# The first chunk of a gated scan on one core: other order of taps, VectorE's normalisation, more products, fewer loads, shorter warm-up

### What does this kernel compute?

```python
xr, gate = jnp.split(x @ W_in.T, 2, axis=-1)
xr = xr + t_emb[:, None, :]
xc = silu(conv4_depthwise_causal(xr, W_conv) + b_conv)
xn = (xc - mu) / jnp.sqrt(var + 1e-05) * ln_g + ln_b
Bm, Cm, dt = jnp.split(xn @ W_xproj.T, 3, axis=-1)
dt = jnp.tanh(dt @ W_dt.T + b_dt) * 0.01
Ad = 1.0 + dt * -jnp.tanh(A_log)
Bd = Bm * jnp.minimum(norm(xn), 1.0)
h = jnp.clip(h * ad[:, :, None] + bd[:, :, None] * xt[:, None, :], -10.0, 10.0)   # 512 steps
yt = jnp.einsum('bd,bdh->bh', ct, h)
out = x + ((y + D * xn) * silu(gate)) @ W_out.T
```

### What does the change do?

In chunk 0 only, unless said otherwise. The weights of the gate lie in a tile of their own; the identity matrix comes with the other constants in one load. The warm-up of TensorE is three matrix products of 512 columns in place of four (each is two instructions). The convolution goes from tap 3 to tap 0, tap 3 starts after the first of the three copies of the projected signal, and VectorE makes the diagonals of taps 3 and 2, ScalarE those of 1 and 0. The normalised tile is made by VectorE, from the mean and the reciprocal root directly. The step size is turned out ahead of the other coefficients. The product of step 0 signals for itself, and steps 1 to 3 for themselves together; steps 4 to 7 are also products, made in two pairs from a second set of weights (`w1`), and aren't loaded and scaled any more. In the preparation of chunk 1 the transposes go to another PSUM bank and some calls stand in another order.

```diff
...
@@ -74,7 +75,8 @@
         xs_dram = nc.dram_tensor("xn_scratch", (NCH, 128, DI), F32, kind="Internal").ap()
-        win = sb("win", [128, KT, 2 * DI])
+        win = sb("win", [128, KT, DI])
+        wgate = sb("wgate", [128, KT, DI])
         cols = sb("cols", [128, COLS])
         rows = sb("rows", [NB, (TAPS + 2) * DI + 128])
         diag = sb("diag", [128, TAPS, MT, 128])
...
@@ -211,10 +217,9 @@
         s_out = [sem(f"s_out{j}") for j in range(2)]
-        first = [(cols[:, :], d["cols"]), (ident[:, :], d["ident"])]
         consts = [(wx[:, :, :], d["w_xp"]), (wxdt[:, :], d["w_xdt"]), (wdt[:, :], d["w_dt"])]
-        later = [(win[:, :, DI:2 * DI], d["w_in"][:, :, DI:2 * DI]), (wout[:, :, :], d["w_out"])]
-        FIRST, CONST, LATER = (16 * len(group) for group in (first, consts, later))
+        later = [(wgate[:, :, :], d["w_gate"]), (wout[:, :, :], d["w_out"])]
+        FIRST, CONST, LATER = 16, 16 * len(consts), 16 * len(later)
         READY = (s_first, FIRST)
@@ -250,10 +255,11 @@
             def load_xv(i, k):
                 j = k % 2
-                for s in range(DIRECT, T):
+                begin = DIRECT if from_chunk(i, k, 1) else 2 * DIRECT
+                for s in range(begin, T):
                     stored, read = ready_values(sp, turn(i, k, 16, 16), num(i, k, T, s + 1 - 2 * T))
                     sp.wait_ge(*READY)
-                    if s == DIRECT:
+                    if s == begin:
                         sp.wait_ge(s_scr[j], stored)
                     if from_chunk(i, k, 2):
                         sp.wait_ge(s_pre[1], read)
@@ -290,9 +296,8 @@
                         store_out(i, k - 1)
             load_xt(0, 0)
-            sp.dma_start(win[:, :, 0:DI], d["w_in"][:, :, 0:DI]).then_inc(s_win, 16)
-            for dst, src in first:
-                sp.dma_start(dst, src).then_inc(s_first, 16)
+            sp.dma_start(win[:, :, :], d["w_in"]).then_inc(s_win, 16)
+            sp.dma_start(cols[:, :], d["cols"]).then_inc(s_first, 16)
             sp.dma_start(rows[:, :], d["rows"]).then_inc(s_rows, 16)
             load_xt(0, 1)
             for dst, src in consts:
@@ -338,22 +343,32 @@
                 if n == 0:
                     pe.wait_ge(s_xr, num(i, k, 1, 1))
-                    if from_chunk(i, k, 1):
-                        pe.wait_ge(s_xc, num(i, k))
+                    pe.wait_ge(s_xc, num(i, k))
                 for m in range(MT):
                     pe.matmul(pc[:, 128 * m:128 * m + 128], xr[k % 2][:, m, 32 * n:32 * n + 128], diag[:, n, m, :],
                               start=(n == 0 and m == 0), stop=False)
                 if n == TAPS - 1:
-                    if from_chunk(i, k, 1):
-                        mm = pe.matmul(pc[:, :], psel[:, :], parts[:, :], start=False, stop=True)
+                    pe.matmul(pc[:, :], psel[:, :], parts[:, :], start=False, stop=True).then_inc(s_cv, 1)
+
+            def first_conv():
+
+                pe.wait_ge(s_xrm, 1)
+                for n in (3, 2, 1, 0):
+                    if n >= 2:
+                        pe.wait_ge(s_diag, MT * (4 - n))
                     else:
-                        pe.wait_ge(s_bias, 5)
-                        mm = pe.matmul(pc[:, :], bsel, bias[:, :], start=False, stop=True)
-                    mm.then_inc(s_cv, 1)
+                        pe.wait_ge(s_diaga, MT * (2 - n))
+                    if n == 2:
+                        pe.wait_ge(s_xr, 1)
+                    for m in range(MT):
+                        pe.matmul(pc[:, 128 * m:128 * m + 128], xr[0][:, m, 32 * n:32 * n + 128], diag[:, n, m, :],
+                                  start=(n == 3 and m == 0), stop=False)
+                pe.wait_ge(s_bias, 5)
...
             def row_coef(i, k):
                 pe.wait_ge(s_zx, num(i, k, 1, 1))
-                for n, kind in enumerate((0, 2)):
-                    pe.matmul(pv[1][:, BLK + T * n:BLK + T * n + T], zx[:, kind, :, :].rearrange("p s b -> p (s b)"),
-                              tsel, start=True, stop=True)
+                to = pv[1] if from_chunk(i, k, 1) else pv[2]
+                pe.matmul(to[:, BLK + T:BLK + 2 * T], zx[:, 2, :, :].rearrange("p s b -> p (s b)"),
+                          tsel, start=True, stop=True).then_inc(s_dt, 1)
+                pe.matmul(pv[1][:, BLK:BLK + T], zx[:, 0, :, :].rearrange("p s b -> p (s b)"), tsel, start=True, stop=True)
                 mm = pe.transpose(pv[1][:, TURNED], zx[:, 1, :, :].rearrange("p s b -> p (s b)"), ident[:, :])
                 mm.then_inc(s_blk, 1)
...
+
+                pe.wait_ge(s_w0, 1)
+                pe.wait_ge(s_xn, 1)
+                pe.matmul(pv[0][:, :], w0[0:32, :], xn[0][0:32, :], start=True, stop=True,
+                          tile_position=(0, 0)).then_inc(s_va, 1)
+                pe.wait_ge(s_bc, 1)
+                pe.wait_ge(s_cw, 1)
+                for q in range(1, DIRECT):
+                    mm = pe.matmul(pv[q][:, :], w0[32 * q:32 * q + 32, :], xn[0][32 * q:32 * q + 32, :],
+                                   start=True, stop=True, tile_position=(32 * q, 0))
+                mm.then_inc(s_v0, 1)
+
+            def second_products(q):
+
+                pe.wait_ge(s_w1, 1)
+                pe.wait_ge(s_pre[1], q + 2)
+                for j in range(q, q + 2):
+                    pe.matmul(pv[j][:, :], w1[32 * j:32 * j + 32, :], xn[0][32 * j:32 * j + 32, :], start=True, stop=True,
+                              tile_position=(32 * j, 0)).then_inc(s_v, 1)
...
@@ -514,16 +555,12 @@
                     window(i, k, 4 if fixed is None else 2 * fixed + k)
             pe.wait_ge(s_zero, 1)
-            for n in range(4):
+            for n in range(3):
                 pe.matmul(py[1][:, :], h[:, 7, 0:128], h[:, 7, :], start=True, stop=True)
             pe.wait_ge(s_win, 16)
             project(0, 0)
-            for n in range(TAPS):
-                if n < 2:
-                    pe.wait_ge(s_diag, MT * (n + 1))
-                else:
-                    pe.wait_ge(s_diaga, MT * (n - 1))
-                conv(0, 0, n)
+            pe.wait_ge(s_first, FIRST)
+            first_conv()
             project(0, 1)
             pe.wait_ge(s_const, CONST)
             for m in range(MT):
@@ -540,21 +577,24 @@
             pe.wait_ge(s_parts, 96)
             pe.wait_ge(s_zero, 4)
             conv(0, 1, 3)
-            step_products(0, 0)
+            first_products()
             pe.wait_ge(s_dd, 1)
             skip(0, 0)
+            second_products(0)
             project(0, 2)
-            turn_xhat(0, 1, pv[0])
+            turn_xhat(0, 1, py[1])
+            second_products(2)
             y_group(0, 0, 0)
-            turn_back(0, 1, pv[0])
+            conv(0, 2, 0)
+            turn_back(0, 1, py[1])
             token_coef(0, 1)
-            for n in range(TAPS):
+            for n in range(1, TAPS):
                 conv(0, 2, n)
+            y_group(0, 0, 1)
             row_coef(0, 1)
-            y_group(0, 0, 1)
-            y_group(0, 0, 2)
             pe.wait_ge(s_later, LATER)
             gate(0, 0, 3)
+            y_group(0, 0, 2)
             step_products(0, 1)
             project(0, 3)
             window(0, 1, 1)
@@ -578,12 +618,18 @@
                 half = slice(256 * e, 256 * e + 256)
                 if s == 0 and e == 0:
                     dve.wait_ge(s_ad, num(i, k, 1, 1))
-                    dve.wait_ge(s_v0, num(i, k, 1, 1))
+                    if from_chunk(i, k, 1):
+                        dve.wait_ge(s_v0, num(i, k, 1, 1))
+                    else:
+                        dve.wait_ge(s_va, 1)
+                if s == 1 and e == 0 and not from_chunk(i, k, 1):
+                    dve.wait_ge(s_v0, 1)
                 if s >= 1 or from_chunk(i, k, 1):
                     dve.wait_ge(s_h[e], num(i, k, T, s))
                 if s >= DIRECT and e == 0:
                     dve.wait_ge(s_v, num(i, k, COPIED, s - DIRECT + 1))
-                v = pv[s] if s < DIRECT else xv[k % 2][:, s - DIRECT, :]
+                direct = DIRECT if from_chunk(i, k, 1) else 2 * DIRECT
+                v = pv[s % DIRECT] if s < direct else xv[k % 2][:, s - DIRECT, :]
                 dve.scalar_tensor_tensor(out=pre[:, half], in0=h[:, (s - 1) % 8, half], scalar=ad[k % 2][:, s:s + 1],
                                          in1=v[:, half], op0=ALU.mult, op1=ALU.add).then_inc(s_pre[e], 1)
@@ -620,7 +666,7 @@
             dve.memset(parts[:, :], 0.0)
             dve.memset(psel[:, :], 0.0).then_inc(s_zero, 1)
             dve.wait_ge(s_first, FIRST)
-            for n in range(2):
+            for n in (3, 2):
                 for m in range(MT):
                     dve.tensor_scalar(diag[:, n, m, :], ident[:, :], tapcol[:, n, m:m + 1], None, ALU.mult
                                       ).then_inc(s_diag, 1)
@@ -648,6 +694,10 @@
             for m in range(MT):
```

(101 more changed lines are left out.)

### What did one profiled run look like?

How to read it: one execution, slowest core, us unless ns; L and a number is a source line. 1 busy time by engine, 2 the same in 40 slices (tenths; PEclk the granted TensorE clock), 3 DMA queues, 4 the chain that set the end, 5 groups by cost and what they waited for, 6 DMA issues and landing times.

```text
span 665.4 us, 16647 instructions
## 1 busy us (share of the span) xinstructions
PE 626.5 (94%) x4443; PEld 419.9 (63%) x4443; DVE 643.6 (97%) x2114; ACT 544.9 (82%) x1378; POOL 126.0 (19%) x197
## 2 busy tenths in 40 slices
PE   8889999999999999999999999999999999999767
PEld 5756676666676666667666667666667666666433
DVE  6499999999999999999999999999999999999996
ACT  3689988888988888888888888888898888888751
POOL 0122202212211212211212220221221121222100
PEclk9999999999999999999999999999999999999989
DMA  5387778867778877678976776887667986777880
GB/s 148 92 209 217 202 194 214 212 177 185 182 178 213 214 185 191 177 182 210 213 195 173 189 181 193 213 205 194 182 178 172 216 226 168 195 191 174 191 210 13
DMA packets 75065, 124.04 MB, mean 186 GB/s; under 512 B 8544, under 2 KB 21112, under 8 KB 75016
## 3 DMA queue, kind: packets, MB, share of 16 engines
q1 hardware_dynamic: 75024, 123.62, 73.3%
HBM read 110.97 MB, written 12.58 MB: 186 GB/s over the span
## 4 chain that ended last, share of the span: by engine, by line
DVE 77%; issue 8%; PE 7%; ACT 4%; DMA 3%; SPq 0%; POOL 0%; ACTq 0%; DVEq 0%; POOLq 0%
DVE pre L587 50%; DVE h L595 25%; DVE yg L603 3%; ACT xv L778 2%; DMA xv<-xn_scratch 2%; PE pc L344 1%; DMA xn_scratch<-xn 1%; PE py L518 1%; PE pg L333 1%; PE py L420 1%; ACT zx L747 1%; ACT xn L738 0%; ACT xnT L728 0%; PE pv L369 0%; PE pv L474 0%
## 5 line engine op out<-in xcount | busy, mean ns | idle before, releaser
L587 DVE SCALAR_TENSOR_TENSOR pre<-h,ad,xv 128x256 f32<-128x256 f32 x768 | 335.2, 477 | 0.4 <-ACT xv L778 0.3
L778 ACT ACTIVATE xv<-xv,bc 128x512 f32<-128x512 f32 x384 | 272.7, 749 | 25.2 <-DMA xv<-xn_scratch 25.1
L595 DVE TENSOR_SCALAR h<-pre 128x256 f32<-128x256 f32 x1024 | 249.2, 285 | 0.0
L420 PE MATMUL py<-h,cw 128*32 128x512 f32 x1024 | 136.9, 607 | 11.3 <-DVE h L595 11.2
L344 PEld LDWEIGHTS pc<-diag,xr 128*128 128x128 f32 x1024 | 126.2, 192 | 27.6 <-issue 25.7
L344 PE MATMUL pc<-diag,xr 128*128 128x128 f32 x1024 | 139.5, 280 | 1.4 <-ACT xr L687 1.2
L587 DVE SCALAR_TENSOR_TENSOR pre<-h,ad,pv 128x256 f32<-128x256 f32 x256 | 110.9, 475 | 2.9 <-PE pv L400 2.9
L333 PEld LDWEIGHTS pg<-xt,win 128*128 128x128 f32 x512 | 59.6, 191 | 23.4 <-issue 23.4
L942 POOL TENSOR_SCALAR ad<-th,acol 128x16 f32<-128x16 f32 x32 | 33.0, 1032 | 204.9 <-ACT th L757 166.2
L333 PE MATMUL pg<-xt,win 128*128 128x128 f32 x512 | 65.4, 281 | 0.0
L432 PE MATMUL pg<-win,xtb 128*128 128x512 f32 x128 | 63.5, 618 | 0.0
(11 more groups left out here) (85 smaller groups left out, 702.3 us busy)
## 6 DMA issues: line engine op xcount, KB each, us to landing
xv<-xn_scratch SPq DMA_DIRECT2D x384, 256.0 KB, 4.8
xn_scratch<-xn SPq DMA_DIRECT2D x32, 256.0 KB, 2.0
xt<-in_xT SPq DMA_DIRECT2D x32, 128.0 KB, 4.5
xtb<-in_xT SPq DMA_DIRECT2D x32, 128.0 KB, 5.3
out<-fin SPq DMA_DIRECT2D x32, 128.0 KB, 5.0
win<-in_w_in SPq DMA_DIRECT2D x2, 512.0 KB, 5.2
wout<-in_w_out SPq DMA_DIRECT2D x1, 512.0 KB, 5.8
rows<-in_rows SPq DMA_DIRECT2D x1, 100.0 KB
```

What stands on the lines that cost most here:

```text
L420: mm = pe.matmul(py[k % 2][32 * q:32 * q + 32, :], c_of[:, 128 * r + 32 * q:128 * r + 32 * q + 32], h[:, (4 * r + q) % 8, :], start=False, ...
L587: dve.scalar_tensor_tensor(out=pre[:, half], in0=h[:, (s - 1) % 8, half], scalar=ad[k % 2][:, s:s + 1], in1=v[:, half], op0=ALU.mult, op1= ...
L595: dve.tensor_scalar(h[:, s % 8, half], pre[:, half], -CLIP, CLIP, ALU.max, ALU.min).then_inc(s_h[e], 1)
L778: act.activation(xv[j][:, n, :], xv[j][:, n, :], ACT.Copy, scale=bc[j][:, s:s + 1]).then_inc(s_v, 1)
```

### How fast was the old version?

| what | us |
|---|---|
| median of 3 runs (lowest, highest) | 667.5 (666.28, 667.88) |
| the profiled execution, its own time | 667.13 |
| the profiled execution, its span | 665.4 |
| TensorE busy | 626.5 (94%) |
| VectorE busy | 643.6 (97%) |
| ScalarE busy | 544.9 (82%) |
| GpSimd busy | 126.0 (19%) |
| VectorE's share of the chain that ended last | 77% |
| chunk 0's normalised tile made by ScalarE | from 19.07, for 0.81 |
| first step of the scan begins at | 26.81 |

### Did it help?

The kernel needs nearly the same time, 0.28% less.

The kernel after takes 665.36 us (median of 16 runs, 664.56 to 667.08), the kernel before 667.24 us (median of 16, 666.28 to 668.33). The ratio is 0.9972, with a 95% interval of 0.9965 to 0.9979: 1.88 us faster, 1.4 to 2.3 us by the interval. The limit of 0.3% is 2.0 us, so the median lies just inside "within 0.3%", and the interval reaches across it. The profiled execution of the kernel after took 666.14 us, 0.8 us more than its median, with a span of 664.4 us; the one of before took 667.13 us with a span of 665.4 us. So the two traces differ by 1.0 us, and they hold 1.0 of the 1.88 us.

The account below looks back on a forecast made before the run. VectorE was taken to bound the kernel from 26.81 us on, so an earlier first step pays: 1.1 + 0.6 + 0.1 + 0.3 - 0.2 = 1.9 us, from 667.5 to 665.6 us, range 664.3 to 667.2 us.

Parts of the forecast that it names:

- Warm-up: TensorE's start: two fewer matmuls of 512 columns let the projection start earlier, 1.1 us saved of a possible 1.6.
- Loads: Start of the kernel: the joint load of constants only has to keep up with the shorter start; no size of its own.
- Taps: First convolution: tap 3 needs only the first of three pieces of the signal, of 0.60 us; 0.6 us saved.
- Normalising on VectorE: Ahead of the transposes: they also stand behind TensorE's convolution for chunk 1, so nothing is saved.
- Step 0's own signal: First products ahead of the scan: the four overlap and one alone takes nearly as long; 0.1 us saved.
- Steps 4 to 7 as products: Scan in chunk 0: 0.3 us of the scan's stall of 0.4 us for scaled signals goes.
- the give-back: Scan in chunk 0: next projection about 1 us later, ScalarE's scalings for steps 11 to 15 just in time; 0.2 us back.
- The prediction's way to a slower end: TensorE stays slow through projection and first convolution, eating the saving and 2 us more: 669.5 us; slower by over 0.3%: 0.05.

### Why was the prediction right in its time, and where it was wrong in its steps?

**The main cause.** The kernel got 1.88 us faster (667.24 to 665.36 us, ratio 0.9972) because the scan, which bounds the kernel from its first step to its last, starts earlier. In the two traces its start moves from 26.81 to 25.51 us, and the scan itself takes 632.45 and 632.44 us. This was the ground of the prediction, and the traces bear it out: in all eight traces of this case the time of the execution is the start of the scan, plus the scan (632.3 to 632.5 us in six of them, 633.4 and 633.9 us where it stalls), plus a rest of 7.9 us, or of 8.2 us where steps 4 to 7 are products. Two parts of the change make the 1.30 us: the shorter warm-up with the quicker loads (0.76 us) and the convolution that begins with tap 3, after one copy of the signal in place of three (0.50 us). But the two traces hold only 1.0 us of the 1.88 us, and where the rest comes from is in part open.

**Warm-up: 1.1 us forecast, 0.76 us in the traces.** The prediction took 0.82 us for each instruction of the warm-up, so that two fewer could save up to 1.6 us, and counted 1.1 us of that. The mechanism held: most of the warm-up's matmuls ran at half rate (one every 0.85 us for 512 columns) and the projection began when they ended. But eight of them took 6.58 us and six took 5.49 us, so the projection began only 1.14 us earlier (6.73 in place of 7.87 us). In these two executions TensorE came to full rate only around the projection's start, so part of the earlier projection was slow (2.32 in place of 1.95 us), which leaves 0.76 us. With the short warm-up alone in the kernel before, the scan started 0.65 us earlier in the trace, and the time fell by 1.2 us by the medians (667.18 to 665.95 us).

**The moment of the full rate is not fixed.** The prediction treated the rates of one trace as those of the kernel. Weight loads of the warm-up came 0.43 us apart from 4.82 us on in one trace, while in the kernel after they were still 0.85 us apart up to 6.73 us. With two warm-up products in place of three the projection ran at full rate from 4.87 us on in the traced execution, which took 663.97 us, but the ten executions of that kernel spread up to 669.05 us. The Trainium skill, "TensorE: Matmul & The Clock Gate", in "What's actually happening", says that the warm-up is "run-variable" and no count of matmuls to be relied on. The traces agree, with the full rate reached at moments more than 1 us apart.

This is a likely source of much of the spread of a kernel's executions, and of a part of the 0.9 us by which the medians differ more than the traces; neither is shown. The profiled execution of the kernel after took 666.14 us, 0.8 us above its median. In three traces the projection ran at full rate from 6.59 to 6.65 us on and the scan started at 25.03 to 25.10 us; the kernel after would gain 0.4 to 0.5 us by that, an estimate. To come to its median of 665.36 us, the sum of start, scan and rest wants a start at about 24.7 us, also an estimate, and no trace of that kernel shows one.

**Loads: "only has to keep up" was too little.** With the old loads and the short warm-up, the projection waited for its weights until 7.10 us. In the kernel after they were there by 6.73 us, and in the other traces with the new loads the wait for them ended at 4.86, 6.43 and 6.59 us where there was one. So the new loads move this floor forward, and by how much changes from execution to execution by up to 1.7 us. The constants landed at 6.11 in place of 7.43 us, which was never the last wait.

**Taps: 0.6 us forecast, 0.50 us measured.** The prediction subtracted the 0.60 us of the first copy from the 1.19 us between the start of the copies and the convolution. The convolution does not start at that copy's end but 0.09 us behind it (9.69 and 9.78 us). With the wait for all three copies put back the stretch from the first copy to the scan grew by 0.45 us, and the kernel took 666.32 us.

**Normalising on VectorE: nothing forecast, nothing seen.** The tile is done 0.6 us before the transposes, which wait behind the convolution for chunk 1. ScalarE's tile, 1.26 us earlier than its 19.88 us as all else here, would be done at 18.62 us, still ahead of the 18.75 us of the transposes; that is an estimate, and no run put it back. **Step 0's own signal: 0.1 us forecast, 0.04 us seen.** The four products run side by side and end together.

**Steps 4 to 7 as products: 0.3 us less stall and 0.2 us back were forecast, 0.15 us net was seen in chunk 0.** The size was near, the reason for the give-back was wrong: ScalarE's late scalings never held the scan in the trace after. With steps 4 to 7 loaded and scaled again in the kernel after, the time rose by 0.6 us to 665.93 us. In its trace the stretch up to the first gated product (VectorE's product of the scan's output with the gate) was 1.07 us longer and the end 0.3 us shorter. So in the new order of ScalarE's calls the products are worth more than against the kernel before.

**A risk that the prediction had in another place.** TensorE now idles for 1.26 us, until step 1 has read its bank, right ahead of products and a projection that the scan's steps 6 and 7 wait for. The kernel before had an idle time as long (1.42 us), but some 4 us later, with no product behind it that the scan's next steps wait for. In one traced execution the clock fell behind this wait to the level of 1.2 GHz (granted clock 0.52 in 30 to 32 us), the next projection took 3.68 in place of 2.05 us, and the scan waited 1.11 us for the products of steps 6 and 7. That kernel differs from the one after only by a fourth warm-up product; it took 667.21 us, and 666.05 us with two unused products put into the idle time (1.16 us less by the medians, 0.7 us by the ratios to before). The prediction's way to a slower end had this slow rate, but put it in the first projection and convolution. Its sum there was off too: twice 1.95 and 3.81 us cost 5.76 us more, which less the 1.9 us saved gives 671.4 and not 669.5 us. How often the clock falls in the kernel after itself isn't known: its one trace shows it at 1.00 there.

**Missed: 0.3 us given back at the end.** The prediction had no term for the end. ScalarE's first copy of the last turned product starts 1.31 us after VectorE starts its last gated product in the kernel after, and 1.01 us after it in the kernel before. It is 1.31 or 1.32 us in every trace of a kernel with steps 4 to 7 as products, and 1.02 us with those steps scaled again and nothing else undone. So it comes with that part, though nothing of the code at the end is touched; by what way stays open. With it, the products bring 0.15 us and cost 0.30 us against the kernel before, in these traces.

So 665.6 us came close to 665.36 us in part by luck. The two traces give 1.0 us where 1.9 us was summed up: the warm-up was put too high by 0.34 us, the taps by 0.1 us, step 0's signal by 0.06 us; the 0.1 us net for steps 4 to 7 came to 0.01 us over the whole scan, as one more of the later chunks took 0.15 us longer, and the end was missing with 0.30 us. What the medians have beyond the traces, 0.9 us, made up for it, and the prediction had no term for that.

### What carries over to other kernels?

When one engine bounds a kernel from its first piece of work to its last, measure a change ahead of it by that first start, and take each step of the chain to it by what ends last: here a faster tile behind a busy TensorE brought nothing, and a convolution that no longer waits for the second and third of three copies brought 0.45 us, about the time that these two take. Read TensorE's start-up from several executions, since the moment of its full rate moves by more than such a change brings; a single pair of traces can differ from the medians by half of the effect. A part of a change can also cost time far from where it stands, so look at the end of the trace too. A change that lets TensorE wait for a slower engine, right ahead of work on the critical path, can cost more than the wait, as in the one execution in which the clock fell behind it: fill the idle time or move independent work into it.

### What did the runs show of the hardware?

- An idle time of 1.26 us on TensorE (busy 0.74 of 2 us) was followed in one trace by some 3.5 us at the level of 1.2 GHz, and by none in three others with an idle time of 1.24 to 1.26 us in the same place (the kernel after; with two warm-up products; with all three copies ahead of the convolution). The idle time of 1.42 us in the kernel before was followed by none either: its windows show a granted clock of 1.00 up to 36 us.
- The granted clock in the windows was 1.00 in the first 8 us of the trace before, while matmuls of 512 columns there followed each other every 0.85 us, and later ones of the same width took half of that. In start-up the spacing of the instructions is the better witness.
- With the same loads, the weights of the projection were waited for until 4.86, 6.43 or 6.59 us, in one execution each of three kernels.
- Two warm-up products less than before gave the fastest single execution (663.97 us) and the slowest (669.05 us) of all kernels here.
